# GpSimd adds the weight masks of two ungated heads before TensorE turns them

### What does this kernel compute?

```python
q = (xn @ wq.T).reshape(B, N, 2, HEADS, DIM_KEY).transpose(2, 0, 1, 3, 4)     # HEADS = 8
sim = jnp.einsum('pbnhd,hkpd->pbnhk', q, keys)                                # 2 x 32 keys
sx, ix = jax.lax.top_k(sim[0], TOPK)
sy, iy = jax.lax.top_k(sim[1], TOPK)                                          # TOPK = 16
...
scores, pk = jax.lax.top_k(all_scores, TOPK)
indices = jnp.take_along_axis(all_indices, pk, axis=-1)
wd, wu = table_down[indices], table_up[indices]
h = jnp.einsum('bnd,bnhkd->bnhk', xn, wd)
h = jax.nn.gelu(h, approximate=False) * jax.nn.softmax(scores, axis=-1)
out = jnp.einsum('bnhk,bnhkd->bnd', h, wu)
```

### What was edited?

In each half of a tile GpSimd adds the masks of the first two A heads (`add_pair`); TensorE then transposes that sum once (`pair_turn`) in place of two masks. The mask buffers become four. ScalarE waits, before it writes over a buffer of the pair, for the sum or for the transposes that read it. On GpSimd the second half's products no longer wait for `cand_ok` (the candidate sums of VectorE for the next tile); the first addition does, and the second waits for `tau_ok` (the threshold of the next tile). The slots of TensorE's side work are laid out anew.

```diff
@@ -58,15 +58,18 @@
 A_HEADS = (0, 1, 2, 3, 4, 5)
 D_HEADS = (6, 7)
 NA, ND = len(A_HEADS), len(D_HEADS)
-OUT_SLOTS = (5, 7, 8, 9)
-D_SLOTS = (0, 3, 5, 8)
-TURN_SLOTS = (4, 6)
-SCORE_SLOTS = (2, 3)
+OUT_SLOTS = (6, 7, 8, 9)
+SUM_SLOTS = (5, 11)
+D_SLOTS = (0, 2, 4, 8)
+TURN_SLOTS = (3, 7)
+SCORE_SLOTS = (1, 2)
 BIG = 2.0 ** 60
 LOOP_ALIGN = 40
 
 HB = ((1, 2, 4, 5), (4, 5, 6, 7))
 RING = 3
+TURNS = 2 * NA - 2
+FREES = {0: -4, 1: -3, 2: -1, 3: 0, 5: 4, 6: 1, 7: 2, 8: 3, 9: 5, 11: 8}
 AHEAD = 3
 LOWEST = -3.0e38
 SLACK = 2.0 ** -21
@@ -240,7 +243,7 @@
         uv = wk(ND * 64).rearrange("p (h s k) -> p h s k", h=ND, s=2)
         euv = wk(ND * 64).rearrange("p (h s k) -> p h s k", h=ND, s=2)
         pen = [wk(HALF // 2).bitcast(BF16) for _ in range(2)]
-        mexp = [wk(HALF) for _ in range(2)]
+        mexp = [wk(HALF) for _ in range(4)]
         ztT = [wk(NEXP).rearrange("p (b t) -> p b t", b=EB) for _ in range(2)]
         stats = wk(6)
         mv = wk(2)
@@ -260,7 +263,7 @@
 
             "w_in", "wq_in", "late_in", "x_in0", "x_in1", "x_in2", "x_in3", "ident_ok", "pool_const", "pool_step",
             "dve_step", "dve_setup", "setup_pe", "setup_act", "act_vec", "phi0_ok", "x_turned", "xT_done", "fence",
-            "passed", "cand_ok",
+            "passed", "cand_ok", "a_sum",
 
             "y_full", "sq_done", "var_full", "var_ln", "rs_done", "norm_done", "vT_turned", "v_done",
 
@@ -461,6 +464,12 @@
                         euv[:, d, 1, :].unsqueeze(1).broadcast_to([P, HI, KEYS]),
                         ALU.mult).then_inc(S["d_wgt"], 1)
 
+            def add_pair(t, hf):
+
+                pool.wait_ge(S["a_exp"], t * (2 * NA) + hf * NA + 2)
+                a, b = hf * NA % 4, (hf * NA + 1) % 4
+                g.tensor_tensor(mexp[b], mexp[a], mexp[b], ALU.add).then_inc(S["a_sum"], 1)
+
             def add_heads(t, hf):
 
                 pool.wait_ge(S["d_cut"], t * (2 * ND) + (hf + 1) * ND)
@@ -476,12 +485,16 @@
 
             def tile(t, q, first, then=None):
                 products(t, 0)
+                products(t, 1)
                 if comes(t + 1):
                     pool.wait_ge(S["cand_ok"], t + 2)
-                products(t, 1)
+                add_pair(t, 0)
                 add_heads(t, 0)
                 if comes(t + 2):
                     split_scores(t + 2, q)
+                if comes(t + 1):
+                    pool.wait_ge(S["tau_ok"], t + 2)
+                add_pair(t, 1)
                 if then is not None:
                     split_xn(then)
                 add_heads(t, 1)
@@ -732,10 +745,14 @@
 
             def a_turn(t, q, n):
                 hf = n // NA
-                if n % NA == 0:
+                if n % NA == 2:
                     need(pe, S["ct_used"], 2 * t + hf - 1)
                 pe.wait_ge(S["a_exp"], t * (2 * NA) + n + 1)
-                sum_up(mexp[n % 2], hf, n % NA == 0, False).then_inc(S["a_turned"], 1)
+                sum_up(mexp[n % 4], hf, n % NA == 2, False).then_inc(S["a_turned"], 1)
+
+            def pair_turn(t, hf):
+                pe.wait_ge(S["a_sum"], 2 * t + hf + 1)
+                sum_up(mexp[(hf * NA + 1) % 4], hf, False, False).then_inc(S["a_turned"], 1)
 
             def d_fill(t, q, k):
                 hf, h = k // ND, D_HEADS[k % ND]
@@ -775,6 +792,8 @@
                             pe.wait_ge(S["sim_evac"], t + 2)
                             need(pe, S["res_ok"], t - 1)
                         scores(t + 2, q, SCORE_SLOTS.index(n))
+                    if n in SUM_SLOTS:
+                        pair_turn(t, SUM_SLOTS.index(n))
                     if n in OUT_SLOTS and not first:
                         outputs(t - 1, 1 - q, OUT_SLOTS.index(n), t + 3 if comes(t + 2) else TILES)
                     if n in TURN_SLOTS and comes(t + 1):
@@ -787,9 +806,9 @@
                         a_fill(t, q, n + 2)
                     elif comes(t + 1):
                         a_fill(t + 1, 1 - q, n + 2 - 2 * NA)
-                    if n:
+                    if n and (n - 1) % NA > 1:
                         a_turn(t, q, n - 1)
-                    elif not first:
+                    elif not n and not first:
                         a_turn(t - 1, 1 - q, 2 * NA - 1)
 
             for grp in range(GROUPS):
@@ -988,8 +1007,11 @@
             def a_weight(t, q, n):
                 h = A_HEADS[n % NA]
                 act.wait_ge(S["a_acc"], t * (2 * NA) + n + 1)
-                need(act, S["a_turned"], t * (2 * NA) + n - 1)
-                f(mexp[n % 2], ps[:, n % RING, :], ACT.Exp, bias=nbias[q][:, h:h + 1]).then_inc(S["a_exp"], 1)
+                if n in (4, 10):
+                    act.wait_ge(S["a_sum"], 2 * t + n // NA + 1)
+                else:
+                    need(act, S["a_turned"], t * TURNS + FREES[n])
+                f(mexp[n % 4], ps[:, n % RING, :], ACT.Exp, bias=nbias[q][:, h:h + 1]).then_inc(S["a_exp"], 1)
 
             def gap_exp(t):
                 act.wait_ge(S["gap_ok"], t + 1)
```

### What did one profiled run look like?

One profiled execution on the slowest core, in us unless ns is written; L12 is line 12 of the kernel. 1 busy time (PEld: TensorE's weight loads), 2 busy tenths in 40 slices (PEclk: granted clock), 3 DMA queues, 4 the chain that ended last, 5 costly groups with the idle time before them and its releaser, 6 DMA issues.

```text
span 865.9 us, 19041 instructions
## 1 busy us (share of the span) xinstructions
PE 795.6 (92%) x4467; PEld 612.2 (71%) x4531; DVE 638.3 (74%) x3425; ACT 703.3 (81%) x1239; POOL 371.3 (43%) x441
## 2 busy tenths in 40 slices
PE   5896899989856899999999999988999999999997
PEld 5332555756425678888888888866788888888885
DVE  3466566872066299999999999913999999999982
ACT  3885463454596899999999999959999999999995
POOL 0100005413121365565665656613556566565552
PEclk9998999999998999999999999989999999999999
DMA  8000000000000000000000000000000000000000
GB/s 217 1 0 0 0 1 0 0 1 0 0 0 16 1 7 11 14 15 9 9 18 9 9 18 10 11 13 6 2 15 16 9 9 18 9 9 18 6 7 14
DMA packets 23192, 11.43 MB, mean 13 GB/s; under 512 B 2396, under 2 KB 23024, under 8 KB 23152
## 3 DMA queue, kind: packets, MB, share of 16 engines
q1 hardware_dynamic: 23152, 10.98, 4.6%
HBM read 4.68 MB, written 2.10 MB: 8 GB/s over the span
## 4 chain that ended last, share of the span: by engine, by line
PE 81%; ACT 8%; DVE 5%; issue 3%; DMA 1%; SPq 1%; POOL 0%; DVEq 0%; ACTq 0%; POOLq 0%
PE ps L527 25%; PE ps L524 15%; PE ps L717 11%; PE ps L723 8%; PE ps L759 6%; PE ps L668 3%; PE ps L692 2%; PE ps L693 2%; PE ps L694 2%; ACT arena L877 1%; ACT arena L881 1%; PE ps L642 1%; PE ps L644 1%; PE ps L643 1%; DVE arena L1125 1%
## 5 line engine op out<-in xcount | busy, mean ns | idle before, releaser
L527 PE MATMUL ps<-ident,arena 128*128 128x128 f32 x1933 | 294.7, 275 | 8.7 <-DMA arena<-in_x 8.4
L527 PEld LDWEIGHTS ps<-ident,arena 128*128 128x128 f32 x1933 | 243.0, 142 | 50.5 <-issue 7.8
L992 ACT ACTIVATE arena<-ps,arena 128x512 f32<-128x512 f32 x384 | 277.3, 722 | 0.9 <-PE ps L723 0.8
L985 ACT ACTIVATE arena<-ps,arena 128x512 bf16<-128x512 f32 x384 | 274.9, 716 | 1.6 <-PE ps L717 0.9
L717 PE MATMUL ps<-sel,att_lo 128*128 128x512 f32 x384 | 190.7, 497 | 1.6 <-ACT arena L992 1.2
L458 POOL TENSOR_TENSOR arena<-arena 128x512 f32<-128x512 f32 x128 | 131.8, 1052 | 104.8 <-DVE arena L1279 100.2
L1347 DVE SCALAR_TENSOR_TENSOR arena<-ps,arena 128x512 f32<-128x512 f32 x128 | 95.7, 748 | 48.8 <-PE ps L524 48.3
L467 POOL TENSOR_TENSOR arena<-arena 128x512 f32<-128x512 f32 x64 | 81.9, 1280 | 102.1 <-DVE arena L1347 102.1
L723 PE MATMUL ps<-arena,neg_ident 128*128 128x512 bf16 x320 | 122.0, 381 | 1.6 <-ACT arena L985 1.6
L717 PEld LDWEIGHTS ps<-sel,att_lo 128*128 128x128 f32 x384 | 72.9, 190 | 18.6 <-ACT arena L992 13.3
L759 PEld LDWEIGHTS ps<-up,arena 128*128 128x128 f32 x512 | 76.1, 191 | 8.3 <-DVE arena L1354 2.0
(11 more groups left out here) (185 smaller groups left out, 1395.5 us busy)
## 6 DMA issues: line engine op xcount, KB each, us to landing
arena<-in_x SPq DMA_DIRECT2D x4, 512.0 KB, 6.3
arena<-xnT SPq DMA_DIRECT2D x32, 64.0 KB, 1.9
arena<-x2T SPq DMA_DIRECT2D x32, 64.0 KB, 1.8
out<-arena SPq DMA_DIRECT2D x32, 64.0 KB, 1.6
arena<-in_table_down SPq DMA_DIRECT2D x1, 512.0 KB
arena<-in_ffn_wq SPq DMA_DIRECT2D x1, 512.0 KB, 7.2
w<-in_W SPq DMA_DIRECT2D x2, 256.0 KB, 5.5
up<-in_table_up SPq DMA_DIRECT2D x1, 512.0 KB, 6.1
```

The costliest lines, as they stand in the source:

```text
L527: return mm(dst, src, idn, is_transpose=True, start=start, stop=stop, skip_group_check=True)
L985: f(pen[n % 2], ps[:, n % RING, :], ACT.Relu, bias=cutb[q][:, h:h + 1], scale=-BIG).then_inc(S["a_pen"], 1)
L992: f(mexp[n % 2], ps[:, n % RING, :], ACT.Exp, bias=nbias[q][:, h:h + 1]).then_inc(S["a_exp"], 1)
```

### What were the times without the change?

| | before |
|---|---|
| timed, median | 868.99 us |
| profiled execution, its own time | 867.64 us |
| span of the profile | 865.9 us |
| TensorE matmul busy | 795.6 us (92%) |
| ScalarE busy | 703.3 us (81%) |
| VectorE busy | 638.3 us (74%) |
| GpSimd busy | 371.3 us (43%) |
| granted TensorE clock, mean | 0.982 |
| share of the chain that ended last: TensorE / ScalarE / VectorE | 81% / 8% / 5% |

### Faster or slower?

The kernel now needs 2.2% more time.

The kernel after the change took 890.32 us in the median (889.27 to 891.15); the kernel before took 870.67 us beside it. The ratio is 1.0224, with a 95% interval of 1.019 to 1.0258: the change made the kernel slower by 2.2%.

What follows compares the result with a forecast made beforehand. It took TensorE to set the pace before, at 16.3 us a tile, and VectorE after, at about 15.65; 0.65 us saved over 31 tiles, 20 us, gave 849 us, range 838 to 863.

Steps and rivals of the forecast that it cites:

- TensorE sheds one set of transposes in each half tile: TensorE, each half tile: four head masks and one sum turned instead of six masks; 1.14 us less, about 15.1 a tile.
- VectorE needs 15.3 us a tile and will set about 15.65: VectorE: 15.3 us of work a tile plus short waits sets the pace at about 15.65 us, saving 0.65.
- GpSimd's 2.56 us more a tile fit: GpSimd: two additions of 1.28 us more a tile; with 9.8 us already used, 12.4 us fits.
- The way to the other side: Unheld second products stretch VectorE's sums, addition ends late, ScalarE waits twice; 1.2 us a tile lost, 885 us; slower chance 0.09.
- 0.65 us a tile: Last-stage token tiles: saving expected with VectorE setting the pace, instead of TensorE's 1.14; over 31 tiles 20 us.
- the 15.1 us a tile estimated for ScalarE and for TensorE: ScalarE: 13.7 us for 24 large activations plus about 1.4 for five small; TensorE: about 15.1 after shedding 1.14.

### Why was the prediction wrong?

**The main cause.** VectorE's operations with two SBUF inputs were held until a running GpSimd operation ended, and this made VectorE the engine that sets the pace. In 120 us of tiles its busy time rose from 112.13 to 118.61 us with the same instructions in each tile, and the tile from 16.43 to 17.02 us. Two places do most of it: one bias sum of eight elements went from 285 to 1084 ns, and the six candidate sums from 1.21 to 2.05 us a tile. With these operations, the other bias operation and the magnitude ahead of the sums cut to one SBUF input each (leaving out the other operand), and all of GpSimd's work in place, the kernel took 863.64 us instead of 890.32.

The Trainium skill states this rule on its page "SBUF — State Buffer", section "Who interferes with whom": a VectorE instruction with two SBUF inputs contends with a GpSimd instruction that reads SBUF, and the one that comes second fully blocks. The traces agree: the bias sum of the changed kernel ended at 454.25 us, GpSimd's addition at 454.23. By the same section of the Trainium skill a `tensor_reduce` does not contend on this chip, and here it took 0.14 us inside such an addition.

**TensorE sheds one set of transposes in each half tile: right.** In the whole kernel 256 transposes fell away (1933 to 1677), eight a tile, and the weight loads' busy time fell from 612.2 to 577.4 us, 1.09 a tile against the forecast 1.14. But the busy time of TensorE's matmuls does not fall with the work: for one tile it was 16.34 us before and 16.52 after. So 119.35 of 120 us before did not show by itself that TensorE set the pace. The slots, moved alone in the kernel before, made no difference clear of the noise (872.74 against 871.32 us).

**VectorE needs 15.3 us a tile and will set about 15.65: this step failed.** VectorE did become the limit, but it needed 16.82 us a tile and not 15.3 (118.61 of 120 us, at 17.02 us a tile). The 15.3 us were taken over from the trace of the kernel before, where GpSimd's order kept its work mostly away from VectorE's two-input operations. With GpSimd's new additions cut to 16 of 512 columns and its products held back as before, VectorE needed 15.33 us again. Each shift of GpSimd's work had to be laid against VectorE's timeline; the change took it onto two more places there.

**GpSimd's 2.56 us more a tile fit: true of its own time, false of what it does to others.** It was busy for 89.53 of 120 us, so it had room. But its new addition pushed GpSimd's addition of the two D heads 1.24 us later, onto the bias sum. With the new additions cut to 16 of 512 columns the kernel took 876.25 us, 14 us less.

**The way to the other side named the right collision and the wrong payer.** The prediction had GpSimd's products of the second half, no longer held until the candidate sums are done, stretch these sums, and the price come by ScalarE's wait for a late addition, 885 us. The sums did stretch, but ScalarE waited only 0.6 us in seven tiles for the addition. VectorE itself lost the time. That the 885 us lie within 6 us of the measured 890.32 is in part luck. With the additions cut and the products held as before the kernel took 857.39 us, against 876.25 with the products not held. The way was given a 9% chance although the row of before already showed GpSimd standing 2.93 us until the candidate sums were done, a wait that the change takes from the products.

**The gain without collisions came near in size, but not by VectorE.** The prediction gave 0.65 us a tile, with VectorE setting the pace. Two runs without the main collisions, one with VectorE's sums cut to one input and one with GpSimd's additions cut and its products held, had 16.13 and 16.11 us, a gain of 0.3. Part of the rest is a wait in the change: the count that frees one mask buffer asks for one set of transposes too many, and ScalarE stood still for 0.5 us a tile. With that put right and VectorE's sums cut to one input the kernel took 854.53 us, 15.85 us a tile, a gain of 0.58. There VectorE was busy for only 115.00 of 120 us, ScalarE for 118.02 and TensorE for 119.59. So the 15.1 us a tile estimated for ScalarE and for TensorE were too low: ScalarE's busy time alone came to 15.59. That the gain is near 0.65 is luck, and this kernel leaves out part of VectorE's arithmetic. In the changed kernel whole the same correction gave 886.51 us: off the path that sets the end. How much of the collisions a new order of GpSimd's work could avoid with all of the arithmetic kept was not tried.

### What carries over to other kernels?

Before work is given to GpSimd, lay each of its operations, and all those that it pushes later, against VectorE's operations with two SBUF inputs. A tiny VectorE operation can cost almost as much as the GpSimd operation that runs beside it: here 1.08 us beside 1.27. Such a loss does not show as a wait: it shows as an instruction of unchanged shape whose mean grew, and as one engine's busy time rising with the same count of instructions. When an operation is put into an engine's fixed order, or given a new wait there, what stands behind it moves as well, even on an engine that has time to spare.

### What did the runs show of the hardware?

The wait goes both ways. GpSimd's products took 1052 ns in the mean before and 1159 after, and two in a row took 2.32 to 2.72 us where undisturbed ones took 2.06. With most of the VectorE sums beside them cut to one input they took 1096 ns, and when they were held until the sums were done, 1051. A VectorE operation with one input in PSUM was not held: the cut of the D heads' products took 745 ns in the mean after the change and 747 before, and at 444.36 us of the changed kernel 0.74 us with a GpSimd addition beside it. Of two consecutive two-input operations only the first was held: in the changed kernel the bias sum took 1.08 us, and the next one, which started 0.06 us before the addition ended, 0.16.
